# Table head of a graph kernel: batched evictions, later loads, first iteration outside the loop

### Which function is being tuned?

```python
h_s = s @ lin1_ws * a * _inv(S_IN)                                   # node table, 64 columns
h_v = jnp.einsum('nci,cd->ndi', v, lin1_wv) * a[:, :, None] * _inv(V_IN)   # 3 x 32 columns
hid = jax.nn.silu(edge_scalars @ fc_w1 * _inv(R))
w = hid @ fc_w2 * _inv(FC_HID)
w1, w2, w3, w4, w5 = jnp.split(w, [64, 128, 160, 192], axis=-1)
es, ev = h_s[edge_src], h_v[edge_src]
e0, e1 = edge_attr[:, :1], edge_attr[:, 1:4]
m_s1 = w1 * es * e0
m_s2 = w4 * jnp.einsum('eci,ei->ec', ev, e1) * _inv(3)
m_v1 = (w2 * es)[:, :, None] * e1[:, None, :]
m_v2 = w3[:, :, None] * ev * e0[:, :, None]
m_v3 = w5[:, :, None] * jnp.cross(ev, e1[:, None, :]) * _inv(2)
agg_s = segment_sum(concat([m_s1, m_s2]), edge_dst) * inv_nn         # edges are sorted by destination
agg_v = segment_sum(concat([m_v1, m_v2, m_v3]), edge_dst) * inv_nn
pre = self_connection(s, v) + agg @ lin2                             # scalar and vector parts
out = layernorm(x + concat([silu(pre_s[:, :64]), sigmoid(pre_s[:, 64:96]) * pre_v]))
```

### What does the change do?

The table's product is split by rows: the 64 scalar features, two vector components and the third component are three products instead of two over all 128 rows. Five node tiles share two PSUM banks, and VectorE empties each bank in one instruction. SyncE stores the table, in three parts, ahead of the loads of the other weights, edges and destinations; the third component of x, the first indices and the attributes are loaded from ScalarE's queue. ScalarE zeroes two of the accumulators and a part of x's third component. The first iteration stands in front of the loop on every engine; the counting of passes is now inside VectorE's first iteration, after its fourth multiplication and the second addition of sums, and `s_ctl` is waited for after the first iteration. The first term of the output product is 192 columns wide instead of 160. The diff, cut to its core:

```diff
 C_PA = 0
-C_PB = C_PA + P
-C_W1 = C_PB + P
+C_PB = C_PA + S_CH
+C_W1 = C_PB + V_CH
...
-TERMS = [(0, O_S + 2 * V_CH), (O_S, 3 * V_CH), (0, OUT_V[1]), (0, OUT_V[2]), (0, O_ALL), (O_S, 3 * V_CH), (0, O_ALL)]
+TERMS = [(0, O_ALL), (O_S, 3 * V_CH), (0, OUT_V[1]), (0, OUT_V[2]), (0, O_ALL), (O_S, 3 * V_CH), (0, O_ALL)]
...
-    X_SPLIT = (0, 4, 10, 17, node_tiles)
-    TABLE_SPLIT = (0, 11, 21, node_tiles)
+    BATCH = 5
+    X_SPLIT = [*range(0, node_tiles, BATCH), node_tiles]
+    BATCHES = len(X_SPLIT) - 1
+    STORED = (0, 2, 4, BATCHES)
+    IN_A, IN_B = S_CH + V_CH, 2 * V_CH
+    assert BATCH * IN_A <= 512 - WINDOW and pairs > 3
...
-    WARM_UP = 8
-    DIAGONALS_AT = node_tiles // 2
+    WARM_UP = 6
+    def table_banks(k):
+        return banks[2 * (k % 3):2 * (k % 3) + 2]
...
-                sp.dma_start(xb[0:V_CH, a:b], xb_d[:, a:b]).then_inc(s_x[k], 16)
...
             load_weights(0)
-            for k in range(len(X_SPLIT) - 1):
+            for k in range(BATCHES):
                 load_x(k)
+            for a, b in zip(STORED, STORED[1:]):
+                sp.wait_ge(s_h_sb, 2 * b)
+                sp.dma_start(table[X_SPLIT[a] * P:X_SPLIT[b] * P, :].rearrange("(i p) c -> p i c", p=P),
+                             h_all[:, X_SPLIT[a]:X_SPLIT[b], :]).then_inc(s_table, 16)
             load_weights(1)
-            for half in range(len(HALVES)):
-                load_edges(half, 0)
-            for q in range(len(INDEX_COLS)):
-                load_index(q, 0)
-            sp.dma_start(attr[:, 0:PAIR_ATTR], attr_d[:, 0:PAIR_ATTR]).then_inc(s_attr, 16)
+            load_edges(0, 0)
+            sp.dma_start(dst_units[:, :], dst_units_d).then_inc(s_dstu, 16)
+            load_edges(1, 0)
+            sp.dma_start(dst_tiles[:, :], dst_tiles_d).then_inc(s_dstt, 16)
...
-            sp.wait_ge(s_ctl, 1)
+            sp.wait_ge(s_first, 1)
...
+                to_next_pass(False)
+                after = pair_of(sp, pair_reg)
+                for half in range(len(HALVES)):
+                    edges_of_next(1, half, after)
+                load_next(1, False)
+                sp.wait_ge(s_ctl, 1)
+                sp.reg_mov(reg, 2)
+                sp.reg_mov(next_tile_reg, 0)
+                with sp.Fori(1, iterations(sp)):
+                    load_next(sp.snap(reg, min_val=1, max_val=pairs * max_passes))
...
-            pool.wait_ge(s_ones, 1)
-            pool.memset(xb[2 * V_CH:P, :], 0.0).then_inc(s_zero_low, 1)
-            pool.wait_ge(s_zero_low, 1)
...
+            pool.wait_ge(s_const, 11)
+            pool.memset(xb[2 * V_CH:P, :], 0.0).then_inc(s_zero_low, 1)
+            pool.wait_ge(s_zero_low, 1)
             pool.memset(acc_k[:, NN:], 0.0).then_inc(s_zeroed, 1)
             pool.memset(end_moments[:, :], 1.0).then_inc(s_end_zero, 1)
             pool.memset(eps[:, :], 1e-5).then_inc(s_end_zero, 1)
-            pool.wait_ge(s_ctl, 1)
...
-                pool.reg_mov(reg, 0)
-                with pool.Fori(0, iterations(pool)):
+                pool.reg_mov(reg, 1)
+                gather_pair(0, False)
+                pool.wait_ge(s_ctl, 1)
+                with pool.Fori(1, iterations(pool)):
...
-            act.dma_start(dst_units[:, :], dst_units_d).then_inc(s_dstu, 16)
-            act.dma_start(dst_tiles[:, :], dst_tiles_d).then_inc(s_dstt, 16)
+            for k in range(BATCHES):
+                a, b = (t * P for t in X_SPLIT[k:k + 2])
+                act.dma_start(xb[0:V_CH, a:b], xb_d[:, a:b]).then_inc(s_x[k], 16)
+            for q, (a, b) in enumerate(INDEX_COLS):
+                act.dma_start(index[q][:, :], src_d[0:1, :, a:b].rearrange("a p n -> (a p) n")).then_inc(s_index[q], 16)
+            act.dma_start(attr[:, :], attr_d[:, 0:PAIR_ATTR]).then_inc(s_attr, 16)
             def scale(rows, col, n, by):
                 w = w_of(rows, col, n)
                 return nc.scalar.activation(w, w, ACT.Copy, scale=by)
-            act.wait_ge(s_weights[0], 16)
-            scale((0, S_CH), C_PA, P, 1 / math.sqrt(S_CH))
-            scale((S_CH, P), C_PA, P, 1 / math.sqrt(V_CH))
-            scale((0, V_CH), C_PB, P, 1 / math.sqrt(V_CH)).then_inc(s_lin1, 1)
-            act.wait_ge(s_nodes, 16)
-            for i in range(node_tiles):
-                if i == DIAGONALS_AT:
-                    act.wait_ge(s_const, 1)
-                    act.wait_ge(s_spans, 1)
-                    eye = ident[0:n_units, 0:n_units]
-                    nc.scalar.activation(diag[:, 0:n_units], eye, ACT.Copy, scale=lo[0:n_units, 0:1])
-                    nc.scalar.activation(diag[:, n_units:], eye, ACT.Copy, scale=passes[0:n_units, 0:1])\
-                      .then_inc(s_diag, 1)
-                act.wait_ge(s_h_mm, i + 1)
-                nc.scalar.activation(h_all[:, i, :], w_ps[i % 4][:, 0:FEAT], ACT.Copy, scale=node_attr[:, i:i + 1])\
-                  .then_inc(s_h_sb, 1)
-                if i + 1 in TABLE_SPLIT:
-                    a = TABLE_SPLIT[TABLE_SPLIT.index(i + 1) - 1]
-                    act.wait_ge(s_h_sb, i + 1)
-                    act.dma_start(table[a * P:(i + 1) * P, :].rearrange("(i p) c -> p i c", p=P),
-                                  h_all[:, a:i + 1, :]).then_inc(s_table, 16)
+            act.wait_ge(s_ones, 1)
+            zeros = ones[:, :].rearrange("p (i c) -> p i c", i=1).to_broadcast([P, node_tiles, P])
+            for c in range(2):
+                nc.scalar.activation(acc_c[:, c * NN:(c + 1) * NN].rearrange("p (i c) -> p i c", c=P), zeros, ACT.Copy,
+                                     scale=0.0).then_inc(s_zeroed, 1)
+            nc.scalar.activation(xb[V_CH:2 * V_CH, :].rearrange("p (i c) -> p i c", c=P), zeros[V_CH:2 * V_CH], ACT.Copy,
+                                 scale=0.0).then_inc(s_xb_zero, 1)
...
+            act.wait_ge(s_h_sb, 2 * BATCHES)
             for half in (0, 1):
                 lay_attributes(0, half)
             silu(0, 0, True)
             silu(0, 1, True)
+            act.wait_ge(s_const, 1)
+            act.wait_ge(s_spans, 1)
+            eye = ident[0:n_units, 0:n_units]
+            nc.scalar.activation(diag[:, 0:n_units], eye, ACT.Copy, scale=lo[0:n_units, 0:1])
+            nc.scalar.activation(diag[:, n_units:], eye, ACT.Copy, scale=passes[0:n_units, 0:1]).then_inc(s_diag, 1)
...
-            nc.vector.memset(xb[V_CH:2 * V_CH, :], 0.0).then_inc(s_xb_zero, 1)
             dve.wait_ge(s_const, 2)
             nc.vector.tensor_copy(iota_ps, iota[:, :]).then_inc(s_iota_ps, 1)
-            for c in range(2):
-                nc.vector.memset(acc_c[:, c * NN:(c + 1) * NN], 0.0).then_inc(s_zeroed, 1)
+            dve.wait_ge(s_weights[0], 16)
+            for rows, col, n, by in (((0, S_CH), C_PA, S_CH, S_CH), ((S_CH, P), C_PA, S_CH, V_CH), ((0, V_CH), C_PB, V_CH, V_CH)):
+                w = w_of(rows, col, n)
+                nc.vector.tensor_scalar(w, w, 1 / math.sqrt(by), None, ALU.mult).then_inc(s_lin1, 1)
+            dve.wait_ge(s_nodes, 16)
+            for k in range(BATCHES):
+                a, b = X_SPLIT[k:k + 2]
+                dve.wait_ge(s_h_mm, k + 1)
+                for bank, n, c in zip(table_banks(k), (IN_A, IN_B), (0, IN_A)):
+                    by = node_attr[:, a:b].rearrange("p (i c) -> p i c", c=1).to_broadcast([P, b - a, n])
+                    nc.vector.tensor_tensor(h_all[:, a:b, c:c + n], bank[:, 0:(b - a) * n].rearrange("p (i c) -> p i c", c=n),
+                                            by, ALU.mult).then_inc(s_h_sb, 1)
...
+            nc.vector.tensor_copy(base_i[:, :], unit_rows[:, 0:n_units])
...
+            link(nc.vector.tensor_copy(passes_i[:, 0:end], pair_passes[:, 0:end]))
+            dve.sem_inc(s_first, 1)
+            def count_passes():
+                dve.wait_ge(s_const, 11)
...
+                link(nc.vector.tensor_scalar(passes_i[:, pairs:], total[:, :], -1.0, None, ALU.add))
+                dve.sem_inc(s_ctl, 1)
...
+            dve.wait_ge(s_xb_zero, 1)
+            dve.wait_ge(s_zero_low, 1)
             with dve.register("vector_iteration") as reg, dve.register("window_a") as window_a, \
                     dve.register("window_b") as window_b, dve.register("vector_pair") as pair_reg, \
                     dve.register("vector_pass") as pass_reg, dve.register("vector_step") as step_reg:
@@ -951,9 +996,8 @@
                 dve.reg_mov(pair_reg, 0)
                 dve.reg_mov(pass_reg, 0)
-                with dve.Fori(0, iterations(dve)):
-                    it = counted(dve, reg)
-                    v, j = pair_of(dve, pair_reg), pass_of(dve, pass_reg)
+                def iteration(it, v, j, first=False):
...
+                    if first:
+                        count_passes()
...
+                iteration(0, pair_of(dve, pair_reg), pass_of(dve, pass_reg), True)
+                with dve.Fori(1, iterations(dve)):
+                    iteration(counted(dve, reg), pair_of(dve, pair_reg), pass_of(dve, pass_reg))
...
```

(126 more changed lines are left out.)

### What does the profiler show before the change?

The page is one execution under the profiler, slowest core; times in us unless marked ns, Lnnn a source line. Parts: engine busy times, 40 slices in busy tenths (PEclk is TensorE's granted clock), DMA queues, the critical chain, the costliest instruction groups (busy, mean ns, idle before and its releaser), DMA issues.

```text
span 1050.1 us, 37003 instructions
## 1 busy us (share of the span) xinstructions
PE 888.0 (85%) x10536; PEld 585.6 (56%) x10536; DVE 776.5 (74%) x2262; ACT 434.4 (41%) x1311; POOL 775.4 (74%) x827
## 2 busy tenths in 40 slices
PE   7888888888888888888888888888888888888886
PEld 6555555555555555555555555555555555555554
DVE  6677777777777777777777777777777777777776
ACT  5434343434343434343434343434343434343433
POOL 4777777777777777777777777777777777777773
PEclk8899999999999999999999999999999999999999
DMA  8444444444444344434444444444444344444342
GB/s 249 104 113 101 113 101 113 101 113 101 112 101 113 101 113 101 113 101 113 101 113 101 113 101 113 101 113 101 113 101 113 101 113 101 113 101 113 101 113 51
DMA packets 127637, 114.69 MB, mean 109 GB/s; under 512 B 59746, under 2 KB 106156, under 8 KB 127628
## 3 DMA queue, kind: packets, MB, share of 16 engines
q0 software_dynamic: 38688, 66.08, 25.8%
q1 hardware_dynamic: 60492, 32.37, 12.6%
q10 hardware_dynamic: 28448, 16.13, 5.1%
HBM read 107.58 MB, written 6.92 MB: 109 GB/s over the span
## 4 chain that ended last, share of the span: by engine, by line
issue 39%; POOL 38%; DMA 11%; DVE 5%; PE 3%; DVEq 1%; POOLq 1%; SPq 0%; ACT 0%; ACTq 0%
POOL arena L510 38%; DMA arena<-h_table,index 9%; DVE arena L833 3%; DMA index<-src_dram 1%; DVE arena L824 1%; DMA acc_k<-xb_dram 1%; PE bank L1131 1%; DVEq L333 1%; POOLq L506 1%; PE bank L1076 0%; PE bank L1078 0%; PE bank L1167 0%; DMA h_table<-arena 0%; DVEq L352 0%; DVE newton L917 0%
## 5 line engine op out<-in xcount | busy, mean ns | idle before, releaser
L510 POOL DMA_INDIRECT arena<-h_table,index x806 | 762.5, 946 | 258.3 <-issue 223.3
L1131 PE MATMUL bank<-arena,selector 128*32 128x192 f32 (+2 forms) x6448 | 374.0, 331 | 148.9 <-DVE arena L833 148.7
L1131 PEld LDWEIGHTS bank<-arena,selector 128*32 128x32 f32 x6448 | 220.3, 109 | 238.7 <-DVE arena L833 204.5
L824 DVE TENSOR_TENSOR arena<-bank,arena 128x256 f32<-128x256 f32 x461 | 179.9, 390 | 220.9 <-DMA arena<-h_table,index 201.4
L833 DVE TENSOR_TENSOR arena<-bank,arena 128x288 f32<-128x288 f32 x806 | 331.9, 447 | 0.0
L1105 PE MATMUL bank<-weights,hidden 64*128 64x224 f32 x1614 | 217.0, 380 | 0.0
L1105 PEld LDWEIGHTS bank<-weights,hidden 64*128 64x128 f32 x1614 | 136.4, 186 | 107.0 <-issue 68.2
L861 DVE TENSOR_TENSOR selector<-arena,bank 128x1024 f32<-128x1024 f32 x116 | 126.2, 1088 | 13.2 <-issue 3.3
L1089 PE MATMUL bank<-edges,weights 128*128 128x512 f32 x232 | 119.1, 595 | 2.4 <-ACT hidden L565 2.4
L565 ACT ACTIVATE hidden<-bank 128x512 f32<-128x512 f32 x116 | 63.1, 544 | 134.2 <-PE bank L1089 82.5
L606 ACT ACTIVATE acc_t<-acc_k 128x512 f32 x57 | 36.0, 631 | 187.5 <-DVE acc_c L882 187.5
(11 more groups left out here) (108 smaller groups left out, 528.5 us busy)
## 6 DMA issues: line engine op xcount, KB each, us to landing
edges<-edges_dram SPq DMA_DIRECT2D x59, 256.0 KB
arena<-h_table,index POOLq DMA_INDIRECT x806
edges<-edges_dram SPq DMA_DIRECT2D x59, 192.0 KB
rows_in<-rows_dram ACTq DMA_DIRECT2D x57, 80.5 KB
out_dram<-normed ACTq DMA_DIRECT2D x57, 80.0 KB
xa_t<-xa_dram ACTq DMA_DIRECT2D x57, 64.0 KB
index<-src_dram SPq DMA_DIRECT2D x174, 2.0 KB
attr<-attr_dram SPq DMA_DIRECT2D x58, 28.0 KB
```

Of the source, the lines that this page charges most:

```text
L510: pool.indirect_dma_start(out=gathered[:, j, :], out_offset=None, in_=table, in_offset=bass.IndirectOffsetOnAxis(ap=index[g // 2][:, col:c ...
L824: nc.vector.tensor_tensor(products[:, g, 0:n, AT_ES:].rearrange("p t (a c) -> p t a c", a=2)[:, :, :, 0:S_CH], wv[:, :, 0:2 * S_CH].rearra ...
L1131: last = nc.tensor.matmul(sums_ps[ab][c * WINDOW:(c + 1) * WINDOW, to:to + count * length], selector[:, j * P + c * WINDOW:j * P + (c + 1) ...
```

### How long did it take before?

| what | value |
|---|---|
| time, median of 3 runs | 1052.43 us (1052.35 to 1053.5) |
| the profiled execution's own time | 1051.88 us |
| its span | 1050.1 us, mean granted clock 0.993 |
| busy: TensorE matmul, VectorE, GpSimd, ScalarE | 85%, 74%, 74%, 41% |
| chain that ended last, by engine | issue 39%, POOL 38%, DMA 11%, DVE 5%, PE 3% |
| gathers (L510) | 806, 946 ns each |
| last store of the table | 320.0 KB, landed 3.5 us after its issue |
| destinations by unit (`dst_units`) | 448.0 KB, landed 5.3 us after its issue |

### What happened to the run time?

The edit cost 3.2% of the run time.

The changed kernel takes 1086.38 us (median of 4, 1085.51 to 1087.51) against 1052.54 us before: a ratio of 1.032, 95% interval 1.0302 to 1.0338. Its profiled execution took 1085.51 us, with a span of 1083.7 us against 1050.1.

The account below looks back on a forecast made before the run. GpSimd's gathers were taken to set the time: the first would start 8.3 us earlier, but a wait of some 7 us ahead of iteration 1 would leave 1.5, so 1052.4 - 1.5 = 1050.9 us, range 1047.5 to 1054.5.

Parts of the forecast that it names:

- the gathers from the fifteenth on set the end: GpSimd: only moving the gathers of iteration 1 and later moves the end; the fifteenth goes from 44.50 us to near 43.
- the wider output product: In the loop: the wider output product stays hidden behind the gathers, 1.25 us apart.
- the last eviction of the table ends near 14 us: Head: the last eviction ends near 14 us, so the first gather starts at 18.5 us, 8.3 us earlier.
- the gain is returned as a wait of some 7 us ahead of iteration 1: GpSimd: the fifteenth gather waits for s_ctl, after counting ends at 42.5 us; 1.5 of 8.3 us are left.
- the unit rows are back about 5 us behind the destinations: VectorE: destinations land near 20 us, then about 5 us pass until the unit rows are back and copied.
- The way to the other side, destinations at 23 us or late turned sums, 1054 us: Before iteration 1: either delay makes gathers resume near 46 us; chance of slower by over 0.2% was 0.21.

### Why was the prediction wrong?

The kernel is 3.2% slower, 1086.4 us against 1052.5, where 1050.9 us was forecast. The gathers on GpSimd set the end, and the fifteenth of them comes 34.0 us later (78.54 us against 44.50). The main cause is the head on TensorE: the node table is ready 20.9 us later, of which 7.3 us are a late start and 13.8 us the slower products (8.2 us for changes between products over 64 and over 32 rows, 5.5 us for TensorE's clock, which stayed low under them). The other 13.1 us are a pause of GpSimd ahead of iteration 1.

- **That the gathers from the fifteenth on set the end:** right. They come 34.0 us later, and the span is 33.6 us longer. Both the wider output product and the loop stay without effect: GpSimd is busy 37.8 us in every 50 us of the loop, before and after.
- **That the last eviction of the table ends near 14 us:** this is the step that failed; it ended at 44.5. The estimate counted fewer evictions and free DMA queues, though before the change the evictions only followed TensorE (the last product ended at 22.3, the last eviction at 22.7), and it took no time at all for the new products and scalings. Two things stood against it.
  - *The late start.* The scalings of the weights moved from ScalarE to VectorE, beside GpSimd's memsets. They took 11.08 us (0.19, 2.73 and 8.10) beside two memsets of 2.76 and 8.10 us, and ended at 13.75, as the second memset did (13.72); with the memsets made to wait for them they took 0.61 us, and the kernel took 1075.8 us, a ratio of 1.024 instead of 1.032. The Trainium skill, SBUF — State Buffer, Who interferes with whom, states that a `tensor_scalar` can take the port pair shared with GpSimd, and that the one who issues first keeps it for its whole instruction. The trace agrees.
  - *The slower products.* A tile took 1.18 us instead of 0.45 to 0.85, for two reasons. The first is the change between products over 64 and over 32 rows, twice a tile. At the low clock (1.2 GHz) a pass took 0.21 us at 128, 64 and 32 columns alike, which fits the load of 128 columns of x as what sets it. The two products over 64 rows ran side by side, so the three narrow products took four such steps, 0.85 us, no fewer than the two wide ones; the two changes added 0.16 us each. With the products of a batch grouped by rows, two changes in five tiles instead of ten, a batch took 4.59 us instead of 5.90 and the kernel 1078.6 us, ratio 1.027. The second reason is the clock, which by the durations stayed low under the narrow products to the last. With the old two 128-column products put back alone, it rose after the first ten products, a tile took 0.45 us from there on, and the kernel took 1069.2 us, ratio 1.018. Three narrow products over all 128 rows took 1.28 us a tile, six steps with none side by side, and did not raise the clock either. With TensorE kept at work until the narrow products began, their first tiles took 0.70 us, and then the granted clock fell to 0.50 under them.
- **That the gain is returned as a wait of some 7 us ahead of iteration 1:** the mechanism was right and the size was not; it was 13.1 us. The destinations landed 3.9 us behind the first gather, where the prediction had 1.5 (2.4 us more), VectorE stood 2.5 us for the turned sums of TensorE at its low clock, and from the end of the counting to the gather it was 1.9 us, where the prediction had 0.5. With the counting put ahead of the first iteration the fifteenth gather came 5.7 us earlier. That the unit rows are back about 5 us behind the destinations held (51.7 to 56.5 us). But late destinations covered a second wait, which the prediction did not name: the diagonals now stand behind the hidden layer, whose edges are loaded behind the stores. With the zeroing behind the scalings, the old products, the counting ahead of the first iteration and the destinations ahead of the stores all together, VectorE waited 9.7 us for them at a ratio of 1.0074; with the diagonals ahead too, the time was level with before, 1050.4 us against 1050.6 (ratio 0.9997, 0.9987 to 1.0007).
- **The way to the other side, destinations at 23 us or late turned sums, 1054 us:** the late sums were there, but as 2.5 of 34 us.

The 13.8 us of slower products divide in this way, an estimate from these rows: 25 tiles at 0.85 us, two wide products at the low clock throughout, are 21.3 us; the changes of row size bring them to 29.6 (8.2 us), and against the 15.8 us of before, where the clock was high for a part of the tiles, 5.5 us are left to the clock. At the high clock narrow products were slower too, 0.70 us a tile against 0.45.

Why the clock was low from the first product on was not tried by itself. Standing idle was not needed for it: with the zeroing behind the scalings TensorE began 1.3 us behind its warm-up, and the first tile took 1.18 us all the same. The rows point at the warm-up, which the change cuts from 8 products to 6: six took 2.90 us, 0.24 us a pass, eight took 3.46, so the last two came at 0.14 us a pass, and the first four products of the kernel before still ran at the high rate. The changed kernel with 8 was not run.

### What carries over to other kernels?

A product's cost is its loads as well as its columns: cutting the zeros out, by making three narrow products of two wide ones, saved no step at all. Where products over different numbers of rows alternate, count the changes; group them, or keep one size. And read from the durations whether the clock stays up under the new form. Before an operation is moved to another engine, look at what runs beside it there; the profile's duration of the same operation elsewhere (0.95 us for three scalings) says nothing of a shared port. When loads are put behind stores, follow each one to its first reader and to what stands behind that reader in the same queue, since one late wait covers the next.

### What did the runs show of the hardware that was not expected?

The granted clock shown was not always the one that TensorE ran at. In the table by stretch of the changed kernel (columns as above) it reads 1.00 here:

```profile
14.00:16.00 2.00, 2.00 (x12) 1.70 (x12) 0.00 (x0) 2.00 (x1) 0.00 (x0) 1.00 0.00 0
...
50.00:53.00 3.00, 1.90 (x3) 0.50 (x2) 1.32 (x2) 0.60 (x1) 2.08 (x4) 1.00 1.02 352
```

but the 512-column product at 49.04 took 2.07 us, as long as at a granted clock of 0.50 with the old products (2.08 us), and twice the 1.02 us of before. The durations put the clock at 1.2 GHz. The Trainium skill, TensorE: Matmul & The Clock Gate, Seeing it yourself, warns that the clock events of a trace can be unreliable; this trace agrees.

In the run with the long warm-up the clock fell near 19 us while TensorE worked on narrow products without a gap. Products over rows 0 to 63 and over rows 64 to 127 started 0.01 us apart and ran together; a change between 64 and 32 rows cost 0.16 us at the low clock. And GpSimd's memsets held VectorE's scalings (11.08 us for 0.61) but not VectorE's memsets, which took 2.73 us beside them in the kernel before.
